# The last groups, the output weights and the last token chunk in another order, in a gated-recurrence layer with routed low-rank experts

**Profile.** The page is one execution under the profiler, slowest core; times in us unless marked ns, Lnnn a source line. Parts: engine busy times, 40 slices in busy tenths (PEclk is TensorE's granted clock), DMA queues, the critical chain, the costliest instruction groups (busy, mean ns, idle before and its releaser), DMA issues.

```text
span 1479.2 us, 20035 instructions; the slowest of 8 cores (1466.6 to 1479.2 us)
## 1 busy us (share of the span) xinstructions
PE 1364.6 (92%) x6850; PEld 636.7 (43%) x6850; DVE 855.0 (58%) x1453; ACT 357.6 (24%) x673; POOL 45.2 (3%) x65
## 2 busy tenths in 40 slices
PE   1367899999999999999999999999969999999996
PEld 1233344444444444444444444444424444444442
DVE  2777767546546645655744654665554555555554
ACT  2644322112121221211212122121123233233221
POOL 1101000000000000000000000000000000000000
PEclk9999999999999999999999999999999999999998
DMA  9535457518255463382652232231186144243231
GB/s 205 176 95 134 76 91 107 86 35 111 61 71 72 86 85 59 57 115 35 88 79 56 39 75 43 44 79 36 71 267 221 58 140 137 85 139 108 89 115 57
DMA packets 31586, 139.90 MB, mean 95 GB/s; under 512 B 2784, under 2 KB 17280, under 8 KB 18304
## 3 DMA queue, kind: packets, MB, share of 16 engines
q0 software_dynamic: 7248, 59.94, 26.8%
q1 hardware_dynamic: 23808, 72.39, 14.8%
q10 hardware_dynamic: 432, 6.29, 1.3%
HBM read 174.43 MB, written 36.70 MB: 143 GB/s over the span
## 4 chain that ended last, share of the span: by engine, by line
PE 83%; DMA 7%; DVE 5%; issue 3%; ACT 2%; SPq 0%; POOL 0%; DVEq 0%; ACTq 0%; POOLq 0%
PE ps L374 58%; PE ps L512 15%; PE ps L462 4%; PE ps L491 4%; DMA gs<-og 3%; DMA aop<-wob 2%; DMA aop<-x 2%; DVE stats L669 2%; PE ps L474 1%; ACT aop L535 1%; PE ps L487 0%; DVE aop L683 0%; PE ps L365 0%; DVE wset L710 0%; DVE aop L695 0%
## 5 line engine op out<-in xcount | busy, mean ns | idle before, releaser
L374 PE MATMUL ps<-aop,wset 128*128 128x512 bf16 x4480 | 976.5, 381 | 18.0 <-DVE cu L778 6.9
L374 PEld LDWEIGHTS ps<-aop,wset 128*128 128x128 bf16 x4480 | 438.9, 98 | 551.9 <-issue 31.2
L512 PE MATMUL ps<-aop,wset 128*128 128x512 bf16 x896 | 207.7, 384 | 12.3 <-DMA aop<-wob 9.9
L512 PEld LDWEIGHTS ps<-aop,wset 128*128 128x128 bf16 x896 | 87.2, 99 | 114.8 <-issue 18.9
L590 ACT ACTIVATE cu<-ps 128x512 f32<-128x512 f32 x80 | 47.6, 595 | 358.1 <-PE ps L374 358.0
L773 DVE TENSOR_TENSOR cu<-ps,cu 128x512 f32<-128x512 f32 x80 | 55.1, 689 | 120.3 <-PE ps L374 99.3
L567 ACT ACTIVATE sg<-ps 128x512 bf16<-128x512 f32 x128 | 74.6, 597 | 162.4 <-DVE ps L781 67.0
L781 DVE TENSOR_TENSOR ps<-ps,cu 128x512 f32<-128x512 f32 x80 | 56.0, 700 | 76.5 <-PE ps L374 75.9
L778 DVE TENSOR_TENSOR cu<-ps,cu 128x512 f32<-128x512 f32 x80 | 55.3, 692 | 72.5 <-PE ps L374 72.1
L793 DVE TENSOR_TENSOR ps<-ps,cu 128x512 f32<-128x512 f32 x80 | 55.7, 696 | 55.9 <-PE ps L374 55.9
L801 DVE TENSOR_TENSOR ps<-ps,cu 128x512 f32<-128x512 f32 x80 | 55.7, 696 | 35.8 <-PE ps L374 35.3
(11 more groups left out here) (104 smaller groups left out, 787.5 us busy)
## 6 DMA issues: line engine op xcount, KB each, us to landing
wset<-wp POOLq DMA_DIRECT2D x45, 1024.0 KB, 10.4
aop<-x SPq DMA_DIRECT2D x16, 1024.0 KB, 6.8
wob<-wo POOLq DMA_DIRECT2D x4, 2048.0 KB, 28.4
wset<-x SPq DMA_DIRECT2D x8, 1024.0 KB, 6.9
fh<-x SPq DMA_DIRECT2D x8, 1024.0 KB, 5.3
gs<-og SPq DMA_DIRECT2D x28, 256.0 KB, 3.4
wset<-gs SPq DMA_DIRECT2D x8, 896.0 KB, 8.3
aop<-wob ACTq DMA_DIRECT2D x3, 2048.0 KB, 18.1
```

The costliest lines, as they stand in the source:

```text
L374: ins = e.matmul(out, w_op(m, wop)[:, kk * 128:(kk + 1) * 128], a_op(i, op)[:, kk * H:(kk + 1) * H], start=(kk == 0 and name in ("P1", "P6 ...
L512: ins = e.matmul(ps[n][:], tokens, wo_sb[n][:, k * 512:(k + 1) * 512], start=False, stop=(k == KD - 1), skip_group_check=True)
```

**Old kernel.**

| what | us |
|---|---|
| median of 3 runs | 1482.43 (1481.81 to 1538.75) |
| profiled execution, its own time | 1480.84 |
| its span on the slowest core | 1479.2 (cores 1466.6 to 1479.2) |
| TensorE matmul busy | 1364.6 (92%) |
| VectorE busy | 855.0 (58%) |
| ScalarE busy | 357.6 (24%) |
| the 4480 matmuls of the groups, busy | 976.5, with 18.0 idle before them |
| TensorE busy from 1080 to 1100, 1100 to 1120 | 14.93, 12.79 of 20 |
| TensorE busy from 1440 to 1460, 1460 to 1479.2 | 14.81 of 20, 10.80 of 19.2 |

**Reference program.**

```
xn = rmsnorm(layernorm(x))                       # 2048 tokens x 2048
ga, gb, zg, z, f = five products of xn with 2048 x 2048 weights
gate = silu(ga) * gb
z = z * sigmoid(zg);  f = sigmoid(f + bias)
h = scan over tokens: h = f * h + z              # bf16
y = (gate * h) @ Wout.T + bias
x = x + layernorm(x) + y
hn = layernorm(x)
sc = hn @ Wr.T                                   # 32 experts
g = softmax(sc), only the two largest kept, normalised
out = sum over experts of g * (hn @ U) @ V       # rank 16 each: 512 columns
x = x + out * (0.9 + 0.2 * (g @ sigmoid(attr @ Wa)))
```

**Modification.** In the passes j from 1 on, the last four groups of a pass change from Z0, Z1, F0, F1 to Z0, F0, Z1, F1. The last group that reads the operands of the first token pair is then the third from the end instead of the second from the end. The loads of three parts of the output weights are issued in the last group but one instead of the last, and the bias of the first chunk is put into PSUM inside the last group. The last chunk is taken out of the loop: its output product goes ahead of the U product of the chunk before and of the V product two chunks back, the steps behind it have an order of their own on each engine, and the V products of the last three chunks use PSUM banks 0 to 3. The last chunk is stored in four column parts, each after its own addition. The arithmetic is the same. The loops over the earlier chunks are rewritten with local functions and keep their order; of these functions, those of TensorE are shown.

```diff
 GROUPS = [(0, p, i) for i in range(2) for p in range(5)]
-GROUPS += [(j, p, i) for j in range(1, NJ) for p in range(5) for i in range(2)]
+GROUPS += [(j, p, i) for j in range(1, NJ)
+           for p, i in ((GA, 0), (GA, 1), (GB, 0), (GB, 1), (ZG, 0), (ZG, 1), (Z, 0), (F, 0), (Z, 1), (F, 1))]
 NG = len(GROUPS)
...
-SET_OF = [g if g < 10 else 5 + g // 2 for g in range(NG)]
+SET_OF = [g if g < 10 else 5 + 5 * j + p for g, (j, p, i) in enumerate(GROUPS)]
 NSET = SET_OF[-1] + 1
 FIRST = [SET_OF.index(m) for m in range(NSET)]
-LAST = [NG - 1 - SET_OF[::-1].index(m) for m in range(NSET)]
-
-SUMS_IN = {FIRST[m] - (1 if m <= 10 else 2): m for m in range(1, NSET)}
+LAST = [max(g for g in range(NG) if SET_OF[g] == m) for m in range(NSET)]
+
+SUMS_IN = {FIRST[m] - (1 if m <= 10 or m % 5 == F else 2): m for m in range(1, NSET)}
 EV = 8
-V_BANK = (6, 4, 5, 6)
+
+
+def v_bank(c, n):
+
+    return n if c >= NC - 3 else (6, 4, 5, 6)[n]
...
-        store_out(e, NC - 1)
+        for n in range(4):
+            e.wait_ge(dve_out.sem, dve_out.at(NC - 1, n))
+            e.dma_start(out=out_h[(NC - 1) * 128:NC * 128, n * 512:(n + 1) * 512],
+                        in_=x1[(NC - 1) % 4][:, n * 512:(n + 1) * 512]
+                        ).then_inc(out_st[(NC - 1) % 4].sem, out_st[(NC - 1) % 4].mark(NC - 1))
...
+        def transpose_gu(c):
+            e.wait_ge(dve_route.sem, dve_route.at(c, "gu"))
+            for k in range(4):
+                ins = e.transpose(gut_ps[:, k * 128:(k + 1) * 128], gu[c % 2][:, k * 128:(k + 1) * 128], idbf[:])
+            ins.then_inc(pe_route.sem, pe_route.mark(c, "gut"))
+
+        def v_of(c, ns):
+            e.wait_ge(act_route.sem, act_route.at(c, "gut"))
+            for n in ns:
+                if c == NC - 3:
+                    e.wait_ge(dve_x1.sem, dve_x1.at(NC - 1, n))
+                elif c > NC - 3:
+                    e.wait_ge(dve_out.sem, dve_out.at(c - 1, n))
+                elif n == 3:
+                    e.wait_ge(dve_out.sem, dve_out.at(c, 0))
+                for k in range(4):
+                    ins = e.matmul(ps[v_bank(c, n)][:], gut[c % 2][:, k * 128:(k + 1) * 128],
+                                   v_sb[:, k * D + n * 512:k * D + (n + 1) * 512],
+                                   start=(k == 0), stop=(k == 3))
+                ins.then_inc(pe_v.sem, pe_v.mark(c, n))
+
+        def transpose_h2(c, v):
+
+            e.wait_ge(act_ln2.sem, act_ln2.at("h2", c))
+            e.wait_ge(dve_ln2.sem, dve_ln2.at("h2", c))
+            if v >= 0:
+                e.wait_ge(dve_out.sem, dve_out.at(v, 1))
+            for k in range(KD):
+                if k == 8 and v >= 0:
+                    e.wait_ge(dve_out.sem, dve_out.at(v, 2))
+                ins = e.transpose(psb[4 + k // 8][:, (k % 8) * 128:(k % 8 + 1) * 128],
+                                  h2[c % 2][:, k * 128:(k + 1) * 128], idbf[:])
+            ins.then_inc(pe_h2t.sem, pe_h2t.mark(c))
+
+        def scores_and_u(c, v):
+
+            e.wait_ge(dve_ln2.sem, dve_ln2.at("h2t", c))
+            e.wait_ge(act_ln2.sem, act_ln2.at("h2t", c))
+            if v >= 0:
+                e.wait_ge(dve_out.sem, dve_out.at(v, 3))
+            ht = h2t[c % 2]
+            for k in range(KD):
+                ins = e.matmul(sc_ps, ht[:, k * 128:(k + 1) * 128], wr_sb[:, k * NE:(k + 1) * NE],
+                               start=(k == 0), stop=(k == KD - 1))
+            ins.then_inc(pe_route.sem, pe_route.mark(c, "sc"))
+            for k in range(KD):
+                ins = e.matmul(ps[6][:], ht[:, k * 128:(k + 1) * 128], u_sb[:, k * 512:(k + 1) * 512],
+                               start=(k == 0), stop=(k == KD - 1))
+            ins.then_inc(pe_route.sem, pe_route.mark(c, "hu"))
...
+        wout(e, NC - 1, 0)
+        transpose_gu(NC - 3)
+        wout(e, NC - 1, 1)
+        transpose_h2(NC - 2, NC - 4)
+        wout(e, NC - 1, 2)
+        wout(e, NC - 1, 3)
+        scores_and_u(NC - 2, NC - 4)
+        v_of(NC - 3, range(4))
+        transpose_h2(NC - 1, NC - 4)
+        transpose_gu(NC - 2)
+        v_of(NC - 2, range(1))
+        scores_and_u(NC - 1, NC - 4)
+        v_of(NC - 2, range(1, 3))
+        transpose_gu(NC - 1)
+        v_of(NC - 2, range(3, 4))
+        v_of(NC - 1, range(4))
...
-            if g == NG - 1:
+            if g == NG - 2:
                 for n in range(3):
                     if n == 0:
 
                         e.wait_ge(cast_st.sem, cast_st.at("all"))
-                        e.wait_ge(pe_prod.sem, pe_prod.at(NG - 2, "P3"))
+                        e.wait_ge(pe_prod.sem, pe_prod.at(NG - 3, "P3"))
...
+                if g == NG - 1:
+
+                    e.wait_ge(b_ld.sem, b_ld.at("all"))
+                    for q in ("22", "11", "21", "12"):
+                        e.wait_ge(dve_gate.sem, dve_gate.at(WHEN[NJ - 1, Z, 1], q))
+                    for n in range(4):
+                        bias_of(0, n)
...
+        h2_of(NC - 2)
+        gut_of(NC - 3)
+        bias_of(NC - 1, 3)
+        h2t_of(NC - 2)
+        h2_of(NC - 1)
+        exp_of(NC - 2)
+        h2t_of(NC - 1)
+        gut_of(NC - 2)
+        exp_of(NC - 1)
+        gut_of(NC - 1)
...
+        x1_of(NC - 1, 0)
+        x1_of(NC - 1, 1)
+        h2t_half(e, NC - 2)
+        x1_of(NC - 1, 2)
+        x1_of(NC - 1, 3)
+        norm2(e, NC - 1)
+        route_head(e, NC - 2)
+        route_tail(e, NC - 2)
+        h2t_half(e, NC - 1)
+        add_v(e, NC - 3)
+        route_head(e, NC - 1)
+        route_tail(e, NC - 1)
+        add_v(e, NC - 2)
+        add_v(e, NC - 1)
```

More of the change, by code:

```diff
@@ L444, in tensor_program @@
         e.wait_ge(wr_ld.sem, wr_ld.at("all"))
-        for c in range(NC + 2):
-            wout(e, c, 0)
[L447 to L452, removed]
-            wout(e, c, 1)
[L454 to L476, removed]
-            wout(e, c, 2)
[L478 to L493, removed]
-            wout(e, c, 3)
@@ new lines, in tensor_program @@
+        for c in range(NC - 1):
+            wout(e, c, 0)
+            if c >= 2:
+                transpose_gu(c - 2)
+            wout(e, c, 1)
+            if c == 2:
+                e.wait_ge(uv_ld[1].sem, uv_ld[1].at("all"))
+            if c >= 2:
+                v_of(c - 2, range(4))
+            if c >= 1:
+                transpose_h2(c - 1, c - 2)
+            wout(e, c, 2)
+            if c == 1:
+                e.wait_ge(uv_ld[0].sem, uv_ld[0].at("all"))
+            if c >= 1:
+                scores_and_u(c - 1, c - 2)
+            wout(e, c, 3)
@@ L496, in wout @@
     def wout(e, c, n):
-        if c >= NC:
-            return
         if c == 0:
@@ L613, in scalar_program @@
                 xn_of(e, late(g + 1)[0])
[L614 to L635, removed]
-            if c >= 2:
[L637 to L640, removed]
-                bias_of(c, 3)
[L642 to L658, removed]
@@ new lines, in h2_of @@
+        def h2_of(c):
+            w = l2[:, (c % 2) * 8:(c % 2 + 1) * 8]
+            e.wait_ge(dve_ln2.sem, dve_ln2.at("stat", c))
+            e.activation(w[:, 3:4], w[:, 2:3], AF.Ln).then_inc(act_ln2.sem, act_ln2.mark("ln", c))
+            e.wait_ge(act_ln2.sem, act_ln2.at("ln", c))
+            e.activation(w[:, 4:5], w[:, 3:4], AF.Exp, scale=-0.5).then_inc(act_ln2.sem, act_ln2.mark("rs", c))
+            e.wait_ge(act_ln2.sem, act_ln2.at("rs", c))
+            e.activation(w[:, 5:6], w[:, 6:7], AF.Identity, scale=w[:, 4:5]
+                         ).then_inc(act_ln2.sem, act_ln2.mark("shift", c))
+            e.wait_ge(act_ln2.sem, act_ln2.at("shift", c))
+            if c >= 2:
+                e.wait_ge(pe_h2t.sem, pe_h2t.at(c - 2))
+            e.activation(h2[c % 2][:, 0:1024], x1[c % 4][:, 0:1024], AF.Identity,
+                         bias=w[:, 5:6], scale=w[:, 4:5]).then_inc(act_ln2.sem, act_ln2.mark("h2", c))
@@ new lines, in gut_of, with h2t_of @@
+        def gut_of(c):
+            e.wait_ge(pe_route.sem, pe_route.at(c, "gut"))
+            if c >= 2:
+                e.wait_ge(pe_v.sem, pe_v.at(c - 2, 3))
+            e.activation(gut[c % 2], gut_ps, AF.Identity).then_inc(act_route.sem, act_route.mark(c, "gut"))
+        def h2t_of(c):
+            e.wait_ge(pe_h2t.sem, pe_h2t.at(c))
+            if c >= 2:
+                e.wait_ge(pe_route.sem, pe_route.at(c - 2, "hu"))
+            e.activation(h2t[c % 2][:, 1024:2048], psb[5], AF.Identity
+                         ).then_inc(act_ln2.sem, act_ln2.mark("h2t", c))
@@ new lines, in exp_of @@
+        def exp_of(c):
+            r = rt[:, (c % 2) * 16:(c % 2 + 1) * 16]
+            e.wait_ge(dve_route.sem, dve_route.at(c, "msk"))
+            e.activation(pexp[:, (c % 2) * NE:(c % 2 + 1) * NE], sc_ps, AF.Exp,
+                         bias=r[:, 0:1], accum_out=r[:, 1:2]).then_inc(act_route.sem, act_route.mark(c, "exp"))
+        for c in range(NC - 1):
+            if c >= 1:
+                h2_of(c - 1)
+            if c >= 2:
+                gut_of(c - 2)
+            if c >= 1:
```

(48 more changed lines are left out.)

**Predicted.** TensorE was taken as the bound, busy 1364.6 of 1479.2 us. From 1482.4 us, 11 for the step and 10 for the end were subtracted, giving 1461 us; range 1453 to 1469.

**After the run.** Faster: a run takes 1.5% less time than it did.

The changed kernel takes 1459.83 us against 1482.39 us before. The ratio is 0.9849, 95% interval 0.9826 to 0.9871: 1.5% faster, which is within 2%. One of the four runs of each kernel was in a slower state of the chip (1538.75 and 1583.59 us) and is left out of the ratio. The spans of the cores of the changed kernel lie between 1453.5 and 1458.1 us; before they lay between 1466.6 and 1479.2 us.

The account below looks back on a forecast made before the run.

Parts of the forecast that it names:

- the step: From groups to output products: 13.8 us lost to weight waits and low-clock matmuls; leaving 3 us of waits, it gains 11.
- the end: Behind the last output product: 30.3 us of dependent work and a whole-chunk store; expected gain 10 us with small waits left.
- No gain from TensorE's own work: In the 80 groups, back to back at 12.2 us each: a new order of the same products cannot shorten them.
- the three early weight loads: At the step: issued one group (12.2 us) earlier, they take about 19 us and can all land before the last group ends.
- the fourth part of the output weights: At the step: its load starts after the last group; three output products cover about 11 us, 3 us of waits left.
- the two weight waits and their slow matmuls: At the old step: waits of 2.70 and 7.21 us, then 14 matmuls in 4.84 and 5.42 us against 3.19; 13.8 us in all.
- 7.3 us of U and V products: At the end: last output product comes forward by about 7.3 us, and that work fills the waits for norm and routing.
- The quarter stores: At the end: the whole-chunk store of 4.2 us is replaced, saving about 1 us.
- heavy VectorE group: Second Z group, 13 us: TensorE should not wait; counter-case stalls 5 us in seven passes (35 us), near 1496; slower 0.03.

**Why the prediction was right in its sum and wrong in one step.**

**The sum.** 1461 us were forecast, with 11 us from the step between groups and output products and 10 us from the end; 1459.8 us were measured. The gain has two causes of about the same size: less waiting at the end, and less waiting at the step, with a smaller share from the groups. The new order of the last chunk and its store in quarters, alone, took the kernel from 1482.4 us to a ratio of 0.9924 (11 us). The reordered groups with the early loads and the early bias, alone, gave 0.9932 (10 us), and with only the loads put back into the last group the changed kernel lost 0.67% again (0.9916 against 0.9849). That the forecast came within 1.4 us of the time is luck: the step was put 4.2 us too high (11 against 6.8), the end 1.5 us too low (10 against 11.5), and 2.8 us that came out of the groups were not in the sum at all.

**No gain from TensorE's own work: right.** The forecast said that a new order of the same products cannot shorten the groups. Their 4480 matmuls were busy 976.5 us before and 973.6 us after, in a trace that lacks 92 of the records. The stretch up to the end of the last group became 2.8 us shorter on the slowest core, and there a wait of 3.1 us went away (below); the products themselves took the same time.

**The step: right in kind, too large, and the wrong load was named.** The forecast said that the three early weight loads take about 19 us (6.3 MB at 317 GB/s is nearer 20), so that they land before the last group ends, and that only the fourth part of the output weights would cost time, 3 us, so that 11 us would be gained. The third load took 27.0 us and landed 5.7 us after the last group (before, it had taken 30.1 us); it was in time for its product all the same, and the fourth part cost nothing in the changed kernel. But 6.8 us were gained, since a load that the forecast did not follow held up the very first output product: the bias row. It may be written only when the second Z group is gated, which the new order puts one group later, while the weight loads that it must share the DMA engines with go out one group earlier. It took 15.3 us to land instead of 5.8; TensorE waited 7.09 us and then, at a granted clock of 0.53, took 5.6 us for 14 matmuls that take 3.2 us at full clock, 2.4 us more. With the bias loaded in two halves, the first ahead of the weights, TensorE went from the last group to the output product without a gap, and the kernel was about 4 us faster (a ratio of 0.9821 instead of 0.9849). Then the wait that had been forecast appeared, 0.5 to 4.6 us at the fourth part, against 3 us in the forecast; on the core with 4.55 us its matmuls also took 4.76 us instead of 3.19. So the forecast had the right wait for a kernel whose bias is early, but not for this one. The Trainium skill (DMA: Bandwidth & Descriptors, section Issuing engines are not separate DMA queues) says that loads issued from different engines run on the same 16 DMA engines and interleave. The trace agrees: the weights were issued from ScalarE's queue and the bias from SyncE's, and in the 15.3 us of the bias the DMA share was 0.99, with 2.90 MB moved on the queue of the weights and 1.93 MB on that of the bias (and of the token rows, and of the fourth part at the end):

```profile
q10 hardware_dynamic: 209, 2.90, 61.5%
q1 hardware_dynamic: 251, 1.93, 36.6%
```

The old loss at the step was also counted short. The forecast took 13.8 us from the two weight waits and their slow matmuls; before them TensorE had waited 2.37 us for the bias of the first chunk to be written after the last group, so 16.2 us were lost there, of which about 9.5 (7.1 and 2.4) are still lost.

```profile
1090.84 3.18 PE L512 MATMUL ps<-aop,wset 128*128 128x512 bf16 x14 [2.37 <-ACT ps L543]
```

**The end: right, 11.5 us instead of 10.** The forecast said that 7.3 us of U and V products (3.6 and 4.1 us, which overlap a little), moved behind the last output product, would fill the waits for norm and routing. They did, but for 1.5 us: the waits of TensorE behind the last output product fell from 8.5 to 1.5 us, which is 7.0 us of the gain. The V products no longer follow a pause at a lower clock: 20 matmuls take 4.78 us, and 16 at full clock 3.6, where before 16 took 5.86 and again 5.30 us, 3.9 us too long in all. The quarter stores gave about 0.5 us (3.7 instead of 4.2 us from the last addition to the end), half of what was forecast. These three make 11.4 of the 11.5 us.

**The groups: 2.8 us on the slowest core that were not forecast.** The forecast saw a heavy VectorE group (gates, weight sums, scan and gating together) as a risk and no gain. No stall came: on all eight cores of the changed kernel no wait of TensorE for another engine is recorded between 180 and 1080 us. In the kernel before, four of eight cores have one of 1.7 to 3.1 us there behind VectorE's additions, on the slowest core 3.1 us. VectorE wants to write `og` (the gated state of a pass) in the next pass, and the store of its old content has not landed. With the end alone changed (old order of the groups), core 7 showed, for TensorE and for VectorE:

```profile
PE ps L382 <- DVE cu L837: 3.3, 1, 3.3
```

```profile
DVE og L793 <- DMA gs<-og: 7.5, 1, 7.5
```

The new order gates the first token pair one group earlier, so its store starts earlier, and what that is worth lies in the copy that casts the V weights to bf16 (`vb`, 26.5 to 31.4 us on the cores of the kernel before, issued at 723.6 us on its slowest). In the old order the second half of the store was issued 0.5 us behind that copy and took 26.0 to 37.8 us on the 16 cores of the two kernels that have this order; on the slowest core it landed at 761.8, and VectorE's wait ended at 761.9. In the new order it is issued about 7 us ahead of the copy and took 4.6 to 6.8 us on all 32 cores of the four kernels that have it. A kernel with only the copy moved was not run. The wait was there on four cores of the kernel before and on four with the end alone changed (and for VectorE on a fifth), and on none in four kernels with the new order. In the time this is not resolved: the new order with late loads (0.9916) and the end alone (0.9924) agree within their intervals, and with late loads the step also changed, so a gain in the groups can be hidden by it.

**What to carry to other kernels.**

When loads are moved earlier, list every other load that runs in the same stretch and what lets each one start; the smallest one, asked for last on full DMA engines, can become what the next stage waits for. A load that lands after others is timed by all that share the engines with it, not by its size alone: here three loads that were put at 19 us took 27. For the end of a kernel, count the work that can stand behind the last long product: work that was ahead of it and is not needed by it fills the waits of the dependent chain and keeps TensorE at full clock. A sum that comes out right should still be checked stage by stage, since here one term was 4.2 us too large and two others together 4.3 us too small.

**What was not expected of the hardware.**

The bias row, 1 MB, landed in 4.5 to 7.4 us on the cores of the kernel before, where 1 MB of token rows and no weights ran beside it, and in 12.5 to 15.3 us in the changed kernel, beside 6.3 MB of weights that had been issued 13 us ahead (2.90 MB were moved on their queue while the bias was under way on the slowest core). Issued together with the weights it was no faster: 13.0 to 16.5 us. On the slowest cores the DMA engines moved 246 GB/s at a share of 0.67 while the bias was under way before, and 317 GB/s at a share of 0.99 after. So the engines did not become slower; the bias had to share them. The two queues got about the same number of packets and not of bytes: from 1080 to 1088 us in the changed kernel the queue of the weights moved 98 packets with 1.61 MB, and that of the bias and the token rows 91 packets with 0.75 MB. Nor did a smaller load help: the second half of the bias, 0.5 MB, asked for while the weights were under way, took 9.3 to 14.9 us, where the first half, asked for before them, took 3.4 to 3.8 us.
